# Transposing the f16 halves of ctx by DMA instead of by TensorE, in a cross-attention and FFN kernel

## The chip, the cores and the metric

One Trainium2 chip, one core. The metric is the device time of one execution in microseconds. Three runs of the kernel before took 2619.84, 2614.34 and 2614.78 us, median 2614.78.

## The reference

For each of 16 batches, x is [256, 2048] and ctx is [256, 2048], both f32.

```python
def attn(q, k, v, Wq, Wk, Wv, Wo, bo, g):     # q = layernorm(x), k = v = ctx
    qh = (Wq q) in 8 heads of 64;  kh = (Wk k);  vh = (Wv v)
    qh = softmax(qh, over the 64 of a head) * 64**-0.5
    kh = softmax(kh, over the 2048 columns)
    context = einsum('bhdn,bhen->bhde', kh, vh)
    out = Wo einsum('bhde,bhdn->bhen', context, qh) + bo
    return out / max(norm over the 256, 1e-12) * g * 256**0.5
x = x + attn(layernorm(x), ctx, ctx, ...)
x = x + ffn(layernorm(x))     # top 2 of 8 experts, each a rank-64 pair lora_A, lora_B
```

The kernel does not form vh. As context = kh vh^T = kh ctx^T Wv^T, it first contracts ctx with the softmaxed kh over the 2048 columns. TensorE contracts over partitions, so both are needed with the 2048 columns on the partitions, that is transposed: `ct` from ctx, `kt` from kh.

## The kernel before, in words

Every f32 operand of a large matmul is split in an f16 high part and an f16 low part; `mac3` (L817) multiplies high by high, high by low and low by high. `opnd` holds the two halves of ctx, later of the normalised x, as [128, 2 halves, 2 row blocks c, 2048]. `ct` is [128, 2 halves, 16 column blocks n, 256]; the same bytes (`ct_m`) later hold `kc`, `bd` and `mm` of the same batch.

The kernel runs in 17 turns, written out by hand per engine (`turns`, L233): turn t does the attention of batch t (called a) and, beside it, the tail of the attention and the FFN of batch t - 1 (called f). The first turn has no f, the last has no a. On TensorE a turn is, in this order:

- `k_tile` 0 to 10 (L873, loop L976), six matmuls of 512 columns each; between them the norms of f (`spread_norms`, `squared_norms`), after each odd tile a group `ct_blocks` (L895) of eight 128x128 transpositions of `opnd` into PSUM bank `tp` 0, from tile 7 on `kt_blocks` (L910), and after tile 10 `z2_blocks(f, 0)`, which waits for `z2_ready`.
- eight steps u (L1002): `k_tile` 11 + u and its `ct_blocks`, a wait for `zt_done`, `z2_blocks(f, u + 1)`, `project` (L945) and `kt_blocks`.
- the contraction of ct with kt (L1026), 96 matmuls, into `kc`.
- 20 steps of the Q part with the second half of the FFN of f, then the out tiles, the last of which ends with `out_ready` at 8.

ScalarE copies each PSUM result: `k_copy` (L414), `ct_copy` (L418), `kt_high`, `z2_high`, and `exp_k` once for every four K tiles. VectorE takes the maxima (`max_k`), the low halves (`low`, L541), the statistics of f (`stats2`, `mean_rstd`, with a power on GpSimd, `rstd`) and the rows of z2 (`z2_rows`, L631), in a fixed order. In the first turn the splitting of the weights (`split_weight`) stands in the place of f's work.

SyncE issues all DMAs in one order: per turn the next ctx (when `z1_split` says that `opnd` and `stage` are free), the output of f, the residual x, and then the next x into `stage` once the next ctx has been split (`ctx_split`), near the end of the turn.

Of the kernel before, what the change touches and what calls it, by code (L numbers as in the profile page):

```python
# [22 lines left out]
F32, F16, U32 = mybir.dt.float32, mybir.dt.float16, mybir.dt.uint32  # L23
ALU = mybir.AluOpType
ACT = mybir.ActivationFunctionType
X = mybir.AxisListType.X

P = 128
HI, LO = 0, 1
# [20 lines left out]
KT_LAG = 7  # L50
MERGE_AT = 11
# [24 lines left out]
def build(nc, x, ctx, wqT, wkT, wvT, woT, bo, g, gateT, aT, bT, out):  # L76
    B, DIM, N = x.shape
    HID = HEADS * DH
    CC = DIM // P
# [12 lines left out]
    with es:  # L92
# [3 lines left out]
        def sem(name):  # L96
            return es.enter_context(nc.semaphore(name))
# [105 lines left out]
        k_ready, k_copied = sem("k_ready"), sem("k_copied")  # L203
        k_max, k_exp = sem("k_max"), sem("k_exp")
        kmx_done = sem("kmx_done")
        ct_ready, ct_done = sem("ct_ready"), sem("ct_done")
        kt_ready, kt_hi, kt_done = sem("kt_ready"), sem("kt_hi"), sem("kt_done")
        st1_done, mv1_done, rs1_done = sem("st1_done"), sem("mv1_done"), sem("rs1_done")
        z1_f, z1_hi, z1_split = sem("z1_f"), sem("z1_hi"), sem("z1_split")
# [47 lines left out]
        @block.sync  # L257
        def _(sp):
            def load_x(a):
                for c in range(CC):  # L260

                    sp.wait_ge(ctx_split, a.at(2, c + 1))
                    sp.dma_start(stage[:, c, :], x_v[a.index, :, c, :]).then_inc(x_in[c], 16)


            for nb in range(NB):
                cols = slice(nb * 512, nb * 512 + 512)
                if nb < NB - 1:
                    sp.dma_start(stage[:, :, cols], c_v[0, :, :, cols]).then_inc(first_in[nb], 16)
                else:  # L270
                    for c in range(CC):
                        sp.dma_start(stage[:, c, cols], c_v[0, :, c, cols]).then_inc(ctx_in[c], 16)
                if nb == 0:
                    sp.dma_start(raw_w[:, 0, :], wkT).then_inc(w_in[0], 16)
            for i, w in ((1, wqT), (2, wvT), (3, woT)):
                sp.dma_start(raw_w[:, i, :], w).then_inc(w_in[i], 16)
            for dst, src in ((wg_raw[:, :, :], gateT), (bo_c[:, :], bo), (g_c[:, :], g)):
                sp.dma_start(dst, src).then_inc(s_in, 16)
            load_x(Turn(None, 0))
            sp.dma_start(raw_a, aT).then_inc(a_in, 16)  # L280
            for i in range(2):
                sp.dma_start(raw_b[i], bT[:, i * 4096:(i + 1) * 4096]).then_inc(b_in[i], 16)

            def body(a, f, more):
                if more:
                    for c in range(CC):

                        sp.wait_ge(z1_split, a.at(2, c + 1))
                        sp.dma_start(stage[:, c, :], c_v[a.next.index, :, c, :]).then_inc(ctx_in[c], 16)
                for c in range(CC):  # L290
                    for h in range(2):
                        cols = slice(h * (N // 2), (h + 1) * (N // 2))
                        if f:

                            sp.wait_ge(fin_done, f.at(8, 4 * c + 2 * h + 2))
                            sp.dma_start(o_v[f.index, :, c, cols], xres[:, c, cols]).then_inc(out_done[c][h], 16)
                for c in range(CC):
                    for h in range(2):
                        cols = slice(h * (N // 2), (h + 1) * (N // 2))
                        if f:  # L300

                            sp.wait_ge(out_done[c][h], f.at(16, 16))
                        elif c + h == 0:

                            sp.wait_ge(w_lo, W_PARTS)
                        if a:
                            sp.dma_start(xres[:, c, cols], x_v[a.index, :, c, cols]).then_inc(res_in[h], 16)
                if more:
                    load_x(a.next)

            turns(sp, body)


# [56 lines left out]
        def _(act):  # L370
# [44 lines left out]
                act.wait_ge(k_ready, a.at(16, i + 1))  # L415
                nc.scalar.activation(ke[:, i % 8, :], k_bank(i), ACT.Copy, scale=1.0 / (S_C * S_W)).then_inc(k_copied, 1)  # L416

            def ct_copy(a, m):  # L418
                act.wait_ge(ct_ready, a.at(8, m + 1))
                src = tp[:, 0, :].bitcast(F16).rearrange("p (h n c) -> p h n c", h=2, n=2)  # L420
                nc.scalar.activation(ct[:, :, 2 * m:2 * m + 2, :], src, ACT.Copy).then_inc(ct_done, 1)

            def z2_high(f, gr):
                act.wait_ge(zt_ready, f.at(8, gr + 1))
                if gr >= 2:
# [18 lines left out]
            def body(a, f, more):  # L444

                for i in range(MERGE_AT if a else 0):
                    k_copy(a, i)
                    if i % 2:
                        ct_copy(a, i // 2)
                    if i == 5:  # L450
                        exp_k(a, i // 4 - 1)
                    if f and i == MERGE_AT - 1:
                        z2_high(f, 0)
                    if i >= KT_LAG:
                        kt_high(a, f, i - KT_LAG)
                    if i == MERGE_AT - 1:
                        exp_k(a, 1)
# [3 lines left out]
                for u in range(GROUPS):  # L461
                    i = MERGE_AT + u
                    if a and i < KTILES:
                        k_copy(a, i)
                        if i % 2:
                            ct_copy(a, i // 2)
                        if i % 4 == 1:
                            exp_k(a, i // 4 - 1)
                    elif a and i == KTILES:
                        exp_k(a, 3)  # L470
                    if f and u + 1 < GROUPS:
                        z2_high(f, u + 1)
                    for kg in KT_AT[u] if a else []:
                        kt_high(a, f, kg)
                    if not f:
                        split_weight(u + 1)

                if a:

                    act.wait_ge(ct_ready, a.at(8, 8))  # L480
                    for c in range(CC):
                        act.wait_ge(z1_f, a.at(2, c + 1))
                        nc.scalar.activation(opnd[:, HI, c, :], stage[:, c, :], ACT.Copy, scale=S_Z).then_inc(z1_hi, 1)
# [332 lines left out]
        def _(pe):  # L816
# [75 lines left out]
                                c == 0, c == CC - 1)  # L892
                last.then_inc(k_ready, 1)

            def ct_blocks(a, f, m):  # L895

                if m:
                    pe.wait_ge(ct_done, a.at(8, m))
                if f and 2 * m > MERGE_AT:
                    pe.wait_ge(kt_done, a.at(16, KT_AT[2 * m - MERGE_AT][-1] + 1))  # L900
                dst = tp[:, 0, :].bitcast(F16).rearrange("p (h n c) -> p h n c", h=2, n=2)
                for h in range(2):
                    for q in range(2):
                        for c in range(CC):
                            n = 2 * m + q
                            last = nc.tensor.transpose(dst[:, h, q, c * P:(c + 1) * P],
                                                       opnd[:, h, c, n * P:(n + 1) * P], ident16[:, :])
                last.then_inc(ct_ready, 1)

            def kt_blocks(a, f, kg):  # L910
                j, t = kg // 4, kg % 4
                if t == 0:
                    pe.wait_ge(k_exp, a.at(4, j + 1))
                if not f:
                    if kg > 2:
                        pe.wait_ge(kt_done, a.at(16, kg - 2))
                elif kg in (1, 2):

                    pe.wait_ge(t_done, f.at(8, 4 + 2 * kg))
                elif kg in (3, 12):  # L920

                    pe.wait_ge(k_copied, a.at(16, 10 if kg == 3 else 15))
                elif kg > 12:
                    pe.wait_ge(kt_done, a.at(16, kg - 1))
                elif kg > 3:

                    m = min((kg + KT_LAG + 1) // 2, NT // 2) if kg < 8 else (7 if kg == 8 else 8)
                    pe.wait_ge(ct_done, a.at(8, m))
                    if kg > 4:
                        pe.wait_ge(kt_done, a.at(16, kg))  # L930
                for q in range(4):
                    n = 4 * t + q
                    last = nc.tensor.transpose(kt_bank(f, kg)[:, q * P:(q + 1) * P],  # L933
                                               kraw[:, j % 2, n * P:(n + 1) * P], ident[:, :])
                last.then_inc(kt_ready, 1)
# [38 lines left out]
            def body(a, f, more):  # L974

                for i in range(MERGE_AT if a else 0):  # L976
# [4 lines left out]
                        squared_norms(f, None, 3)  # L981
                    if f and i == 2:
                        spread_norms(f, 3)
                    if i % 2:
                        ct_blocks(a, f, i // 2)
                    if f and i == MERGE_AT - 1:

                        pe.wait_ge(kt_done, a.at(16, 1))
# [13 lines left out]
                for u in range(GROUPS):  # L1002
                    i = MERGE_AT + u
                    if a and i < KTILES:
                        k_tile(a, f, i)
                        if i % 2:
                            ct_blocks(a, f, i // 2)
                    if f:

                        pe.wait_ge(zt_done, f.at(8, u + 1))  # L1010
# [10 lines left out]

                if a:
                    pe.wait_ge(k_copied, a.at(16, 16))
                    pe.wait_ge(ct_done, a.at(8, 8))
                    pe.wait_ge(kt_done, a.at(16, 16))
                    for n in range(NT):  # L1026
                        for c in range(CC):
# [137 lines left out]
```

## Time and profile before

| | |
|---|---|
| median of three runs | 2614.78 us |
| span of the profiled execution, first to last instruction | 2613.2 us |
| mean granted TensorE clock | 0.991 |
| busy: PE, VectorE (DVE), ScalarE (ACT), GpSimd (POOL) | 2531.3, 1792.7, 1526.1, 530.0 us |
| DMA moved | 147.41 MB, mean 56 GB/s |

The result lists times of whole executions and, for the profiled one, only its span; the difference of the span to the median, 1.6 us, stands for what lies around it. The busy time of PE counts each matmul with a modelled end, so that overlapping ones fill the time between their starts. PE's pace is read from the starts of following matmuls. A time in brackets in a row of a timeline is the idle time of the engine ahead of the instruction, with what ended it.

### The profile page before, as it was taken

How to read it: one execution, taken by the hardware profiler on the slowest of the kernel's cores; microseconds unless marked ns; L12 is line 12 of the kernel's file. 1: busy time of each engine (PE TensorE's matmuls, PEld its weight loads, DVE VectorE, ACT ScalarE, POOL GpSimd, SP SyncE). 2: the span in 40 equal slices, each digit the busy share in tenths (PEclk: the TensorE clock that was granted, in tenths of full speed). 3: DMA queues.
4: the chain of work that ended last, by engine and by line, in shares of the span. 5: the costliest groups of instructions: out<-in, count | busy, mean ns of one | idle time of the engine just before them, and what ended most of it. 6: DMA issues, size and time to landing. Idle time of an engine off the chain costs nothing.

```text
span 2613.2 us, 42240 instructions
## 1 busy us (share of the span) xinstructions
PE 2531.3 (97%) x15296; PEld 1423.1 (54%) x15296; DVE 1792.7 (69%) x3445; ACT 1526.1 (58%) x3649; POOL 530.0 (20%) x432
## 2 busy tenths in 40 slices
PE   6899999999999999999999999999999999999988
PEld 3455555555555555555555555555555555555544
DVE  7866767677576766767667676775767667676662
ACT  7765647656465564655646575564665646656450
POOL 0221302223031220302213022130312203122130
PEclk8999999999999999999999999999999999999998
DMA  5101202012020120201112020120201202012010
GB/s 227 65 33 41 90 33 92 7 49 82 33 97 1 57 74 33 98 3 61 67 41 89 33 73 26 45 85 33 97 1 49 82 33 98 1 57 73 9 57 33
DMA packets 30071, 147.41 MB, mean 56 GB/s; under 512 B 3536, under 2 KB 3664, under 8 KB 21584
## 3 DMA queue, kind: packets, MB, share of 16 engines
q1 hardware_dynamic: 29904, 144.78, 15.0%
q8 instruction: 153, 2.51, 0.4%
q14 instruction: 14, 0.11, 0.0%
HBM read 111.22 MB, written 33.55 MB: 55 GB/s over the span
## 4 chain that ended last, share of the span: by engine, by line
issue 65%; POOL 16%; PE 14%; DVE 3%; ACT 1%; POOLq 0%; DMA 0%; DVEq 0%; ACTq 0%
POOL ke L341 9%; POOL xres L363 5%; PE ps L819 3%; PE ps L820 3%; PE ps L821 3%; POOL rno L357 1%; PE ps L969 1%; PE ps L963 1%; PE ps L964 1%; POOL rs L352 1%; PE tp L1092 1%; PE tp L933 0%; DVE kq L541 0%; PE tp L941 0%; DVE kmx L579 0%
## 5 line engine op out<-in xcount | busy, mean ns | idle before, releaser
L508 ACT ACTIVATE ke<-ps,nqm 128x64 f32<-128x64 f32 x2048 | 445.5, 338 | 79.0 <-DVE nqm L759 78.5
L341 POOL TENSOR_TENSOR ke<-ke,qrcp 128x512 f32<-128x512 f32 x256 | 286.1, 1118 | 842.7 <-DVE qrcp L770 842.7
L819 PE MATMUL ps<-kq,ct_m 128*128 128x512 f16 x1024 | 389.1, 380 | 9.5 <-DVE kq L541 7.6
L820 PE MATMUL ps<-kq,ct_m 128*128 128x512 f16 x1024 | 389.2, 380 | 0.0
L821 PE MATMUL ps<-kq,ct_m 128*128 128x512 f16 x1024 | 389.0, 380 | 0.0
L541 DVE SCALAR_TENSOR_TENSOR kq<-tp,kq 128x512 f16<-128x512 f32 x427 | 289.8, 679 | 140.9 <-ACT kq L411 103.4
L520 ACT ACTIVATE kq<-tp 128x512 f16<-128x512 f32 x256 | 156.2, 610 | 177.1 <-PE tp L1092 177.1
L416 ACT ACTIVATE ke<-ps 128x512 f32<-128x512 f32 x256 | 152.1, 602 | 178.1 <-PE ps L821 178.1
L579 DVE TENSOR_REDUCE kmx<-ke 128x1 f32<-128x512 f32 x256 | 174.3, 681 | 96.7 <-ACT ke L416 82.9
L755 DVE TENSOR_REDUCE nqm<-ps 128x8 f32<-128x512 f32 x256 | 176.3, 689 | 81.8 <-PE ps L821 76.7
L819 PE MATMUL ps<-opnd,wk 128*128 128x512 f16 x512 | 194.7, 380 | 19.4 <-ACT ke L441 10.6
L819 PE MATMUL ps<-wb,zt 128*128 128x512 f16 x512 | 194.3, 379 | 0.6 <-DVE zt L541 0.6
L819 PE MATMUL ps<-wq,opnd 128*128 128x512 f16 x512 | 194.6, 380 | 0.0
L820 PE MATMUL ps<-wq,opnd 128*128 128x512 f16 x512 | 194.6, 380 | 0.0
L821 PE MATMUL ps<-wq,opnd 128*128 128x512 f16 x512 | 194.6, 380 | 0.0
L820 PE MATMUL ps<-opnd,wk 128*128 128x512 f16 x512 | 194.6, 380 | 0.0
L821 PE MATMUL ps<-opnd,wk 128*128 128x512 f16 x512 | 194.5, 380 | 0.0
L963 PE MATMUL ps<-wa,zt 128*128 128x512 f16 x512 | 194.4, 380 | 0.0
L964 PE MATMUL ps<-wa,zt 128*128 128x512 f16 x512 | 194.4, 380 | 0.0
L820 PE MATMUL ps<-wb,zt 128*128 128x512 f16 x512 | 194.3, 379 | 0.0
L821 PE MATMUL ps<-wb,zt 128*128 128x512 f16 x512 | 194.2, 379 | 0.0
L969 PE MATMUL ps<-wa,zt 128*128 128x512 f16 x512 | 193.3, 377 | 0.0
(138 smaller groups left out, 4843.8 us busy)
## 6 DMA issues: line engine op xcount, KB each, us to landing
stage<-in_x SPq DMA_DIRECT2D x32, 1024.0 KB, 5.7
xres<-in_x SPq DMA_DIRECT2D x64, 512.0 KB, 6.7
out<-xres SPq DMA_DIRECT2D x64, 512.0 KB, 2.7
stage<-in_ctx SPq DMA_DIRECT2D x30, 1024.0 KB, 5.0
wb<-in_aT SPq DMA_DIRECT2D x1, 4096.0 KB, 17.7
yz<-in_bT SPq DMA_DIRECT2D x1, 2048.0 KB, 22.1
xres<-in_bT SPq DMA_DIRECT2D x1, 2048.0 KB, 26.2
stage<-in_ctx SPq DMA_DIRECT2D x3, 512.0 KB, 6.6
```

The lines of the kernel that those rows point to most:

```text
L341: nc.gpsimd.tensor_tensor(e, e, r, ALU.mult).then_inc(q_nrm, 1)
L508: last = nc.scalar.activation(ke[:, (s - 1) % 8, cols], ps[:, Q_RING[(s - 1) % 3], cols], ACT.Exp, bias=nqm[:, (s - 1) % 4, h:h + 1], scal ...
L520: nc.scalar.activation(qn[:, HI, :, i * P:(i + 1) * P], tp[:, i % 2, :].rearrange("p (j n) -> p j n", j=HC), ACT.Copy, scale=S_Q).then_inc ...
L541: return nc.vector.scalar_tensor_tensor(out=out_, in0=raw, scalar=scale, in1=high, op0=ALU.mult, op1=ALU.subtract)
L579: nc.vector.reduce_max(kmx[:, i // 4, i % 4:i % 4 + 1], ke[:, i % 8, :], X).then_inc(kmx_done, 1)
L755: nc.vector.tensor_reduce(nqm[:, s % 4, :], ps[:, Q_RING[s % 3], :].rearrange("p (h d) -> p h d", h=HEADS), X, ALU.max, negate=True).then_ ...
L819: nc.tensor.matmul(acc, l_hi, r_hi, start=first, stop=False)
L820: nc.tensor.matmul(acc, l_hi, r_lo, start=False, stop=False)
L821: return nc.tensor.matmul(acc, l_lo, r_hi, start=False, stop=last)
L963: nc.tensor.matmul(ranks, z_hi, wa[:, HI, n, :], start=first, stop=False)
L964: nc.tensor.matmul(ranks, z_hi, wa[:, LO, n, :], start=False, stop=False)
L969: nc.tensor.matmul(ranks, z_lo, wa[:, HI, n, :], start=False, stop=final)
```

## The change

SyncE gets a function `turn_ctx`, called at the top of its body in every turn with a batch a. It waits until both halves of ctx are split and until the out tiles of f are done with `ct_m`, and then issues four DMA transpositions, one for each half and row block, from `opnd` straight into `ct`. `ct_blocks` and `ct_copy` go, with all their calls and the waits for `ct_done` and `ct_ready`; the contraction on TensorE and the first overwriting of `opnd` on ScalarE wait for the count `ct_in` of the DMAs.

```diff
+            def turn_ctx(a, f):
+                sp.wait_ge(ctx_split, a.at(2, 2))
+                if f:
+                    sp.wait_ge(out_ready, f.at(8, 8))
+                else:
+                    sp.wait_ge(first_split, NB - 1)
+                sp.sem_inc(ct_free, 1)
+                for c in range(CC):
+                    for h in (HI, LO):
+                        sp.dma_start_transpose(ct[:, h, :, c * P:(c + 1) * P], opnd[:, h, c, :]).then_inc(ct_in, 16)
+
             def body(a, f, more):
+                if a:
+                    turn_ctx(a, f)
...
-            def ct_copy(a, m):
-                act.wait_ge(ct_ready, a.at(8, m + 1))
-                src = tp[:, 0, :].bitcast(F16).rearrange("p (h n c) -> p h n c", h=2, n=2)
-                nc.scalar.activation(ct[:, :, 2 * m:2 * m + 2, :], src, ACT.Copy).then_inc(ct_done, 1)
...
-                    act.wait_ge(ct_ready, a.at(8, 8))
+                    act.wait_ge(ct_in, a.at(64, 64))
...
-            def ct_blocks(a, f, m):
-                if m:
-                    pe.wait_ge(ct_done, a.at(8, m))
-                if f and 2 * m > MERGE_AT:
-                    pe.wait_ge(kt_done, a.at(16, KT_AT[2 * m - MERGE_AT][-1] + 1))
-                ...
-                last.then_inc(ct_ready, 1)
...
-                elif kg > 3:
-                    m = min((kg + KT_LAG + 1) // 2, NT // 2) if kg < 8 else (7 if kg == 8 else 8)
-                    pe.wait_ge(ct_done, a.at(8, m))
-                    if kg > 4:
-                        pe.wait_ge(kt_done, a.at(16, kg))
+                elif kg > 4:
+                    pe.wait_ge(kt_done, a.at(16, kg))
...
-                    pe.wait_ge(ct_done, a.at(8, 8))
+                    pe.wait_ge(ct_in, a.at(64, 64))
```

## Rows read from the trace of the kernel before

**Rows 1.** the page's busy time, share of the span and instructions of each engine.

```profile
PE 2531.3 (97%) x15296; PEld 1423.1 (54%) x15296; DVE 1792.7 (69%) x3445; ACT 1526.1 (58%) x3649; POOL 530.0 (20%) x432
```

**Rows 2.** the waits of PE: us in total, times, longest.

```profile
PE tp L941 <- DVE zt L541: 8.4, 16, 1.4
PE ps L819 <- DVE kq L541: 7.6, 1, 7.6
...
PE tp L906 <- DVE kq L541: 3.1, 15, 0.2
```

**Rows 3.** by stretches: length, PE PEld DVE ACT POOL busy, PEclk, DMA share, GB/s.

```profile
1104.76:1127.81 23.05, 22.48 (x157) 13.84 (x157) 20.06 (x38) 16.82 (x24) 8.94 (x6) 1.00 0.01 1
1127.81:1150.00 22.19, 21.86 (x157) 12.76 (x158) 11.79 (x20) 12.13 (x20) 0.00 (x0) 1.00 0.00 1
```

**Rows 4.** one line's instructions, L906 and L421: ns min/median/max, first and last start.

```profile
L906 PE MATMUL tp<-ident,opnd x1024: 216/219/219, 12.9 to 2422.0; 128*128 128x128 f16 x171
...
L421 ACT ACTIVATE ct_m<-tp x128: 1018/1021/1129, 13.6 to 2422.3; 128x1024 f16<-128x1024 f16 x128
```

**Rows 5.** timeline of PE, end of the first stretch: start, us, instruction.

```profile
1126.72 0.61 PE L906 MATMUL tp<-ident,opnd 128*128 128x128 f16 x8
1127.81 0.66 PE L941 MATMUL tp<-ident,yz 128*128 128x128 f32 x4 [0.47 <-DVE zt L541]
```

**Rows 6.** timeline of PE, second stretch.

```profile
1137.97 0.61 PE L906 MATMUL tp<-ident,opnd 128*128 128x128 f16 x8
1138.42 0.61 PE L941 MATMUL tp<-ident,yz 128*128 128x128 f32 x4
...
1148.30 0.38 PE L821 MATMUL ps<-opnd,wk 128*128 128x512 f16 x1
1148.51 0.38 PE L819 MATMUL ps<-opnd,wk 128*128 128x512 f16 x1
...
1149.53 0.61 PE L906 MATMUL tp<-ident,opnd 128*128 128x128 f16 x8 [0.21 <-DVE kq L541]
1149.97 0.61 PE L941 MATMUL tp<-ident,yz 128*128 128x128 f32 x4
```

**Rows 7.** timeline of VectorE, first stretch.

```profile
1106.89 0.69 DVE L579 TENSOR_REDUCE kmx<-ke 128x1 f32<-128x512 f32 x1 [1.98 <-ACT ke L416]
...
1119.60 0.69 DVE L579 TENSOR_REDUCE kmx<-ke 128x1 f32<-128x512 f32 x1 [0.91 <-POOL rs L352]
...
1122.84 1.34 DVE L632 TENSOR_SCALAR yz<-xres,mv,rs 128x2048 f32<-128x2048 f32 x1
...
1127.07 0.68 DVE L541 SCALAR_TENSOR_TENSOR zt<-tp,zt 128x512 f16<-128x512 f32 x1
```

**Rows 8.** timelines (SyncE's queue, PE), DMA queue, and DMA issues with us to landing.

```profile
1087.33 3.78 SPq L263 DMA_DIRECT2D stage<-in_x  x2
...
1102.71 0.95 PE L836 MATMUL ps<-ones,ke 128*128 128x1 f32 x8
...
1166.31 0.38 PE L819 MATMUL ps<-kq,ct_m 128*128 128x512 f16 x1
...
q1 hardware_dynamic: 29904, 144.78, 15.0%
...
stage<-in_x SPq DMA_DIRECT2D x32, 1024.0 KB, 5.7
```

**Rows 9.** first turn: timelines of VectorE and PE, and the table by stretches.

```profile
16.80 0.69 DVE L579 TENSOR_REDUCE kmx<-ke 128x1 f32<-128x512 f32 x1 [0.61 <-ACT ke L416]
...
39.91 0.66 PE L933 MATMUL ps<-ident,ke 128*128 128x128 f32 x4 [1.83 <-ACT ke L404]
...
37.90:45.60 7.70, 4.23 (x32) 2.72 (x30) 7.00 (x11) 7.45 (x13) 0.00 (x0) 1.00 0.11 46
45.60:49.50 3.90, 0.04 (x1) 0.00 (x0) 3.87 (x6) 3.90 (x5) 0.00 (x0) 0.56 0.01 2
60.70:67.50 6.80, 6.79 (x19) 2.50 (x20) 5.87 (x9) 1.15 (x1) 0.71 (x1) 0.57 0.00 0
```

More of the change, by code:

```diff
@@ L205, in build @@
         kmx_done = sem("kmx_done")
-        ct_ready, ct_done = sem("ct_ready"), sem("ct_done")
+        ct_free, ct_in = sem("ct_free"), sem("ct_in")
         kt_ready, kt_hi, kt_done = sem("kt_ready"), sem("kt_hi"), sem("kt_done")
@@ L447, in body @@
                     k_copy(a, i)
-                    if i % 2:
-                        ct_copy(a, i // 2)
                     if i == 5:
@@ L464, in body @@
                         k_copy(a, i)
-                        if i % 2:
-                            ct_copy(a, i // 2)
                         if i % 4 == 1:
@@ L893, in k_tile @@
                 last.then_inc(k_ready, 1)
-            def ct_blocks(a, f, m):
-                if m:
-                    pe.wait_ge(ct_done, a.at(8, m))
-                if f and 2 * m > MERGE_AT:
-                    pe.wait_ge(kt_done, a.at(16, KT_AT[2 * m - MERGE_AT][-1] + 1))
[L901 to L907, printed above, removed]
-                last.then_inc(ct_ready, 1)
             def kt_blocks(a, f, kg):
@@ L983, in body @@
                         spread_norms(f, 3)
-                    if i % 2:
-                        ct_blocks(a, f, i // 2)
                     if f and i == MERGE_AT - 1:
@@ L1005, in body @@
                         k_tile(a, f, i)
-                        if i % 2:
-                            ct_blocks(a, f, i // 2)
                     if f:
```

## The prediction

> **What bounds the kernel now.** I read the share of busy time first: TensorE (PE) is busy 97% of the span, every other engine 69% or less [rows 1]. The waits of PE come next [rows 2]: they add up to some tens of microseconds in 2613, so PE is fed nearly everywhere and a PE instruction taken away is worth its pace, as long as nothing else is late behind it. The table by stretches shows where that condition is thin [rows 3]. In the first stretch of a steady turn (1104.76 to 1127.81, the first twelve K tiles with the tail of the batch before) VectorE is busy 20.06 of 23.05 us. In the next one it is busy 11.79 of 22.19 us. The timelines of PE [rows 5, 6] and VectorE [rows 7] then say which engine ends which wait.
>
> **What the change removes.** 1024 PE transpositions (128 groups of eight, eight groups a batch) and 128 ScalarE copies of 1021 ns [rows 4]. A matmul's listed duration is not its pace: one group occupies PE from 1137.97 to 1138.42, 0.45 us for eight [rows 6]. At full worth that is 8 x 0.45 = 3.6 us a turn, 57.6 us over 16 turns. I don't expect full worth.
>
> First stretch of a steady turn, six of the eight groups (m = 0 to 5). In its code the stretch ends with PE waiting for zt_done, the low half of the first z2 pair, and PE already waits there: the sixth group starts at 1126.72, would end at 1127.17, and the next PE instruction starts at 1127.81 [rows 5], released by VectorE (16 such waits, [rows 2]). VectorE's own order up to that instruction is fixed: it starts at 1106.89, when the first K tile has been copied, and runs without a break to the z2 instruction at 1127.07, apart from 0.91 us for GpSimd's reciprocal root [rows 7]. That root and all that VectorE does lie on a chain that holds no ct group: the first K tile stands before the first group. So zt_done comes at the same distance from the start of the turn as now, and PE gets there 6 x 0.45 = 2.7 us earlier and waits: gain 0. The wait will stand in two places. PE reaches z2_blocks(0) after eleven K tiles and must wait for z2_ready, the second z2 row pass, which VectorE starts at 1122.84 and which takes 1.3 us: counted forward by the pace of the tiles PE arrives about 1122.3, so some 1.9 us of idle up to 1124.2. It then does two groups of transpositions and one K tile, to about 1126.4, and waits 1.4 us more for 1127.81. Bounds of this term: 0, and the whole 2.7 us a turn if VectorE could follow; I take 0, because the rows show no gap in VectorE that an earlier PE could close.
>
> Second stretch, groups 6 and 7. Here PE has no waits but one, and VectorE and ScalarE are idle nearly half the time [rows 3]. Group 6 gives its 0.45 us. Group 7 gives 0.45 us and also its wait: the K tile before it has its fourth matmul at 1148.51, two more follow at the pace of 0.21 to 0.22 us that the starts 1148.30 and 1148.51 show, so PE is through at about 1149.16, but the group starts at 1149.53, after VectorE has released bank tp 0 [rows 6]. What stands next, z2_blocks, uses the other bank and is released earlier. That gives 1149.97 - 1149.16 = 0.81 us, with a lower bound of 0.45. Per steady turn 0.45 + 0.81 = 1.26 us, times 15 = 18.9 us. The wait of kt_blocks on ct_done goes with it; what is late next there is kt_done of the group before, which in this stretch is more than 1 us ahead of PE.
>
> First turn (no batch before it, weights being split). Its second half is held by ScalarE and VectorE: 7.45 and 7.00 busy of 7.70 us, then 3.90 and 3.87 of 3.90 [rows 9], and PE starts the contraction after waiting 7.6 us for VectorE [rows 2]. There the ScalarE copies count: eight at 1.02 us would be 8.2 us if all lay on the chain; three lie in the part where ScalarE never rests, and VectorE has only slightly less work. I take 2.5 us, between 0 and 8.2. The last turn has no ctx: 0.
>
> **What it adds.** Four DMA transpositions a batch, 512 KB each, issued by SyncE after out_ready of the batch before (its last out tile ends shortly before the 1102.71 instruction) and needed at the contraction that starts at 1166.31 [rows 8]: 63 us of room, in which DMA moves almost nothing (share 0.01 and 0.00 in [rows 3]). The trace of before holds no DMA transposition, so its cost is bounded. From below: 2 MB at the time of the x loads, 1024 KB landing in 5.7 us [rows 8], 11.4 us. From above: each source row of a 128-column block is a piece of 256 B, 4 x 128 x 16 = 8192 pieces; the mean packet of this trace, which is much larger, takes 0.150 x 16 x 2613.2 / 29904 = 0.21 us of one engine [rows 8]; 8192 x 0.21 / 16 = 107 us. I take a value near the lower end, 10 to 25 us, as a small packet should not cost what one of nearly 5 KB does. Then it is hidden with 40 us to spare, cost 0; beyond 63 us every microsecond costs one in each of 15 turns. Queued behind the new wait on SyncE are the next ctx load, the output stores and the residual loads; the first of them is due 70 us later (the x loads of this turn went at 1087.33, ahead of it), so nothing waits. In the first turn the transpositions queue behind the weights, of which nearly nothing is left to move after 37.9 (DMA share 0.11 up to 45.6), and are needed about 58, shortly before today's 60.70 [rows 9]: with 10 to 17 us they are in time, with 25 they take back up to 5 us once.
>
> Here the pages disagree. The Trainium skill, "DMA: Bandwidth & Descriptors", § Latency and other measured facts, gives 261 GB/s for a DMA transposition, an estimate of 8 us for the 2 MB of a batch: hidden. The Trainium skill, "VectorE: DVE Perf Modes", § The three transpose paths, gives 1309 ns for one 128x128 block; 64 of them in a row would be an estimate of 84 us, late by 21 us a turn, which is rival B below and would end at about 2615 + 15 x 21 - 21 = 2909. No row here shows either.
>
> **Sum.** 18.9 + 2.5 = 21.4 us, against the span of 2613.2 us: 2591.8. The span lies 1.6 us below the median of the runs (2614.78), so I forecast 2593.4 us.
>
> **Rivals.**
> A: the clock of PE falls in the new idle. For it: in the first turn the granted clock is 1.00 through 37.9 to 45.6, where PE is busy only 4.23 of 7.70 us, and it falls to the lower level in 45.6 to 49.5 (mean 0.56) [rows 9]; new idle of 1.9 + 1.4 us within 5.5 us, with transpositions between, is in the neighbourhood. Against: at 39.91 PE resumed at full clock after 1.83 us of idle [rows 9]. Price: after the pause that ends at 60.70 the mean granted clock is 0.57 over 6.8 us [rows 9], that is some 5.8 us at 1.2 GHz instead of 2.4, a loss of 2.9 us; some 1.4 us of that would fall into idle here, so 1.5 to 2.9 us a turn in up to 15 turns, 22 to 43 us, against a gain of 21: from 2594 to 2615, up to 2636. It ends slower once it strikes nearly every turn at more than 1.4 us. I put it at 2620 when it decides.
> B: the transpositions are late. Decides from 63 us a batch; at the upper bound 107 - 63 = 44 us in each of 15 turns, 2615 + 660 - 21 = 3254. Against: the packet time used is that of far larger packets.
> C: full worth. If VectorE's order is not what ends the first stretch, 57.6 us go, and the wait of 0.4 us a turn too: about 2553. Against: 16 waits for zt [rows 2] and the unbroken chain [rows 7].
> D: nothing to be seen: DMA writes into SBUF slow the engines beside them by as much as is saved, 1.3 us a turn. Against: a maximum on VectorE takes 0.69 us at 16.80, under the loads of the start [rows 9], and 0.69 at 1106.89 with DMA at rest [rows 7]. 2615.
>
> **How the numbers follow.** Forecast (gain of 12 to 30 us) 0.66; A 0.15, a third of it slower than before, a third about equal, a third a smaller gain; B 0.07; C or part of it 0.08; D 0.04. A measurement of this kernel can tell 0.2%, 5.2 us, from no change. Faster by more than that: 0.66 + 0.08 + 0.05 = 0.79. Within: 0.04 + 0.05 = 0.09. Slower: 0.07 + 0.05 = 0.12. The range runs from 2572 (half of C's extra gain) to 2612 (A where it nearly eats the gain).
>
> **What would show it.** PE's wait before the first L941 of a turn split in two, about 3.3 us in sum; the VectorE instructions up to there at unchanged distances; groups 6 and 7 gone with 0.8 us at the second; period of a turn 1.3 us shorter; DMA share up right after the last out tile for 10 to 25 us and no engine waiting on ct_in; granted clock 1.00 throughout the steady turns. The forecast is wrong if the first stretch itself gets shorter, if the clock falls, or if PE or ScalarE wait for the DMA.

## The result: 13 us slower, and the profile after

The kernel after takes 2627.7 us (median of five runs, 2624.07 to 2636.47) against 2614.78 us of before (two more runs, 2614.65 and 2617.47, leave its median where it was); the ratio is 1.0047, with a 95% interval of 1.0032 to 1.0063. The forecast was 2593.4 us with a range of 2572 to 2612. The direction is wrong, and the time lies outside the range.

The page of the kernel after: busy times, the granted clock in 40 slices, the hardware DMA queue and the instruction queue.

```profile
PE 2498.0 (95%) x14272; PEld 1373.9 (52%) x14272; DVE 1793.3 (68%) x3445; ACT 1412.2 (54%) x3521; POOL 529.8 (20%) x432
...
PEclk8999999999999999999999999999999999999998
...
q1 hardware_dynamic: 163024, 178.35, 22.9%
q8 instruction: 147, 2.41, 0.4%
```

PE has 33 us less to do than in [rows 1], and the span is still 13.5 us longer, 2626.7 against 2613.2. So PE waits some 47 us more. The waits of PE (us in total, times, longest) say where:

```profile
PE ps L827 <- issue: 25.2, 13, 2.6
PE tp L929 <- DVE yz L638: 23.8, 16, 9.3
PE tp L929 <- DVE zt L547: 19.1, 16, 1.4
```

The second and third line are the two gaps that the prediction placed ahead of and behind `z2_blocks(f, 0)`. In the kernel before, the line for zt has 8.4 us [rows 2], and the one for yz is a single wait in the last turn, which stands in the 23.8 us too:

```profile
PE tp L941 <- DVE yz L632: 9.3, 1, 9.3
```

The first line is new: 13 waits, 25.2 us, and they are put down to "issue", which means that the engine waited for nothing that the profile shows. In the timeline of PE in a steady turn (a time in brackets is the idle time ahead of the row):

```profile
1105.05 0.39 PE L825 MATMUL ps<-opnd,wk 128*128 128x512 f16 x1 [0.61 <-ACT ke L451]
...
1107.00 0.38 PE L826 MATMUL ps<-opnd,wk 128*128 128x512 f16 x1
1108.70 0.38 PE L827 MATMUL ps<-opnd,wk 128*128 128x512 f16 x1 [1.32 <-issue]
...
1126.01 0.65 PE L929 MATMUL tp<-ident,yz 128*128 128x128 f32 x4 [1.53 <-DVE yz L638]
...
1127.15 0.38 PE L826 MATMUL ps<-opnd,wk 128*128 128x512 f16 x1
...
1129.58 0.66 PE L929 MATMUL tp<-ident,yz 128*128 128x128 f32 x4 [1.19 <-DVE zt L547]
```

K tile 0 begins at 1105.05 and K tile 1 at 1106.79; the second matmul of K tile 1 starts at 1107.00, and the third comes 1.70 us later instead of 0.22. That is 1.48 us lost where the profile books 1.32 as idle, because the modelled end of a matmul covers the first 0.16. The other rows are the predicted ones: 1.53 us of idle ahead of the first `z2_blocks` (predicted 1.9) and 1.19 ahead of the second (predicted 1.4), where [rows 5] had only 0.47.

VectorE in the same stretch:

```profile
1107.18 0.69 DVE L585 TENSOR_REDUCE kmx<-ke 128x1 f32<-128x512 f32 x1 [1.50 <-ACT ke L431]
...
1110.55 0.16 DVE L605 TENSOR_SCALAR ssq<-ps 128x4 f32<-128x4 f32 x1 [1.37 <-PE ps L842]
...
1121.37 0.69 DVE L585 TENSOR_REDUCE kmx<-ke 128x1 f32<-128x512 f32 x1 [0.91 <-POOL rs L367]
...
1124.62 1.34 DVE L638 TENSOR_SCALAR yz<-xres,mv,rs 128x2048 f32<-128x2048 f32 x1
...
1128.84 0.68 DVE L547 SCALAR_TENSOR_TENSOR zt<-tp,zt 128x512 f16<-128x512 f32 x1
```

In [rows 7] VectorE went from its first maximum at 1106.89 to the z2 instruction at 1127.07, 20.18 us. Here it goes from 1107.18 to 1128.84, 21.66 us. The 1.48 us more are exactly PE's pause: the norm instruction at 1110.55 needs the matmuls behind it (L842) and waits 1.37 us. So the pause stands ahead of the chain that ends the stretch, and nothing hides it.

The transpositions themselves: the DMA issue by line (median us from issue to landing), and the table by stretches (length, busy times, granted clock, DMA share, GB/s).

```profile
ct_m<-opnd SPq DMA_TRANSPOSE x64, 5.4
```

```profile
1103.76:1117.00 13.24, 11.28 (x63) 6.24 (x63) 9.27 (x18) 4.75 (x9) 7.99 (x5) 1.00 1.12 161
1270.00:1290.00 20.00, 19.44 (x93) 10.91 (x92) 16.50 (x31) 10.36 (x18) 6.40 (x4) 0.85 0.27 51
1291.70:1300.00 8.30, 8.28 (x58) 4.90 (x59) 4.61 (x8) 3.59 (x8) 0.00 (x0) 1.00 0.01 2
```

All four are moved between 1103.76, the first issue, and about 1117, 13 us at a mean of 161 GB/s, and PE or ScalarE never wait for them: the contraction starts 50 us later. The stretch 1270 to 1290 has a mean granted clock of 0.85. In the steady turns of before the clock was 1.00 throughout; here it falls to 1.2 GHz eight times, 44 us in all, each time 0.2 to 2.1 us behind the end of one of the 13 pauses, never in the gaps around z2.

### The profile page after: what moved, and what is told of

It is laid out like the page before. It is cut to its first block, busy times and chain, and to the rows that moved or that the text cites. A ratio compares the mean times of both kernels' runs of the same rounds, so it can differ in the third digit from the quotient of the medians.

```text
span 2626.7 us, 39967 instructions
## 1 busy us (share of the span) xinstructions
PE 2498.0 (95%) x14272; PEld 1373.9 (52%) x14272; DVE 1793.3 (68%) x3445; ACT 1412.2 (54%) x3521; POOL 529.8 (20%) x432
## 4 chain that ended last, share of the span: by engine, by line
issue 65%; POOL 16%; PE 14%; DVE 3%; ACT 1%; POOLq 0%; DMA 0%; DVEq 0%; ACTq 0%
POOL ke L356 9%; POOL xres L378 5%; PE ps L825 3%; PE ps L826 3%; PE ps L827 3%; POOL rno L372 1%; PE ps L957 1%; PE ps L951 1%; PE ps L952 1%; POOL rs L367 1%; PE tp L1076 1%; PE tp L921 0%; PE tp L929 0%; DVE kq L547 0%; DVE kmx L585 0%
## 5 line engine op out<-in xcount | busy, mean ns | idle before, releaser
L825 PE MATMUL ps<-kq,ct_m 128*128 128x512 f16 x1024 | 388.6, 380 | 9.4 <-DVE kq L547 7.5
L827 PE MATMUL ps<-opnd,wk 128*128 128x512 f16 x512 | 200.4, 391 | 25.2 <-issue 25.2
L825 PE MATMUL ps<-opnd,wk 128*128 128x512 f16 x512 | 200.8, 392 | 19.8 <-ACT ke L451 11.0
L826 PE MATMUL ps<-opnd,wk 128*128 128x512 f16 x512 | 200.7, 392 | 0.0
L825 PE MATMUL ps<-wb,zt 128*128 128x512 f16 x512 | 194.8, 380 | 0.6 <-DVE zt L547 0.6
L825 PE MATMUL ps<-wq,opnd 128*128 128x512 f16 x512 | 194.0, 379 | 0.0
```

The source lines that it names most:

```text
L825: nc.tensor.matmul(acc, l_hi, r_hi, start=first, stop=False)
L826: nc.tensor.matmul(acc, l_hi, r_lo, start=False, stop=False)
L827: return nc.tensor.matmul(acc, l_lo, r_hi, start=False, stop=last)
```

## The experiments

Every ratio below is against runs of the kernel before that were made beside that experiment. Their medians are 2617.03 us (the first four experiments), 2615.55 us (the two with 60 instructions, the one with 128, and the kernel after written out) and 2616.37 us (the other three), so a ratio is not exactly the quotient with 2614.78.

Three theories stood against each other. **Fetch behind DMA traffic**: PE's next instructions are late because their fetch shares the DMA engines with the transpositions. **Place in the code**: the change takes 128 transposition instructions (64, each with its weight load) out of the first turn, which stands ahead of the loop, so that the loop head now lies elsewhere in the pieces in which code is fetched, and a piece ends just behind it. **Shared operand**: PE's read of `opnd` is held by the transposition's. For the first two spoke that there were 13 pauses, which is the number of jumps back in a loop of 14 turns, always at the same instruction, and that the turns entered without a jump had none. The trace also records the packets of the instruction queue (16,384 bytes each). Their starts and ends against PE's restart, on the page's time axis:

```
turn    fetch packet starts   ends      PE resumes   behind the end
at 945       945.17           946.13     947.54         1.41
at 1105     1106.38          1107.35    1108.70         1.35
at 1590     1589.89          1590.83    1592.34         1.51
```

The expectations below say 1.0 to 1.2 us, which was read 0.33 us short; all 13 pauses end 1.2 to 1.6 us behind a packet's end. The same records show where the traffic acts. In the kernel before, the next packet behind a jump starts 0.4 to 0.6 us after K tile 0 does; in the kernel after it is 1.25 to 2.5 us, and then takes 0.9 to 1.0 us, no longer than before (0.9 to 1.4). The fetch begins late; it is not itself slow.

### Transpositions later

```diff
                 else:
                     sp.wait_ge(first_split, NB - 1)
+                if f:
+                    sp.wait_ge(k_ready, a.at(16, 7))
```

> The kernel after, with the four DMA transpositions of a turn issued only when seven K tiles of that turn are done (about 10 us later), so that none is in flight when TensorE (PE) jumps back to the head of its loop; PE's program is the same instruction for instruction. In the kernel after, PE stands still for 1.2 to 2.6 us at the third matmul of K tile 1 in 13 turns, which are the turns entered by a jump back, and the pause ends 1.0 to 1.2 us after an instruction-fetch packet of 16 KB. Theory 'fetch behind transpositions': the pause is gone, seven falls of the clock go mostly too, 2592 to 2598 us. Rival 'place in the code' (the fetch is late whatever the DMAs do, because the chunk boundary now lies just behind the loop head): 13 pauses stay at the same instruction, 2622 to 2630 us. Rival 'shared operand' (PE's read of opnd is held by the transposition's read): the pauses move to later K tiles.

Measured: 2604.74 us, ratio 0.9954 (0.9937 to 0.9971). Waits of PE, its timeline, and SyncE's:

```profile
PE ps L829 <- issue: 8.7, 13, 1.0
...
1095.56 0.38 PE L828 MATMUL ps<-opnd,wk 128*128 128x512 f16 x1
1096.97 0.38 PE L829 MATMUL ps<-opnd,wk 128*128 128x512 f16 x1 [1.03 <-issue]
...
1106.07 4.65 SPq L297 DMA_TRANSPOSE ct_m<-opnd  x2
```

The time lies between the two ranges: neither theory had it whole. The transpositions now start 9 us behind the pause, the pause is shorter (8.7 us in sum instead of 25.2), no fall of the clock is left in the steady turns, and the kernel is faster than before. But 13 pauses remain at the same instruction. The pause did not move to later K tiles, where the transpositions now run, which is against the shared operand.

### No transpositions after the first turn

```diff
-                if a:
+                if a and not f:
                     turn_ctx(a, f)
...
+                    lt = wb[:, :, 0:2, :].rearrange("p h a (m c) -> p h (a m) c", c=DIM) if f else ct
```

From the second turn on the contraction reads a constant, `wb`, in place of `ct`, so this kernel leaves out that part of the output; the number and shapes of its matmuls are the same.

> The kernel after without the transpositions of turns 1 to 15 (only those of the first turn are left; from the second turn on the contraction reads a finite constant tile in place of ct, so that part of the output is not computed). PE's program is otherwise the same. It measures the removal alone. 'Fetch behind transpositions' and 'shared operand': no pause, 18.9 us of the steady turns and some 2 to 5 of the first gained, 2590 to 2596 us. 'Place in the code': 13 pauses of 1 to 2.6 us stay at K tile 1, 2615 to 2630 us.

Measured: 2605.93 us, ratio 0.9957 (0.9941 to 0.9974), which is the same as with the late transpositions and in neither range: the pauses stay, but shorter than expected, 0.4 to 1.0 us.

```profile
PE ps L827 <- issue: 9.9, 13, 1.0
```

So 9.9 us in 13 pauses stay with no transposition at all. Counted with the 0.16 us that the profile covers, that is 12.0 us that come with no transposition in flight; the kernel after has 25.2 + 13 x 0.16 = 27.3 us, so the transpositions in flight add 15.3 us.

### Plain copies in place of the transpositions

```diff
-sp.dma_start_transpose(ct[:, h, :, c * P:(c + 1) * P], opnd[:, h, c, :])
+sp.dma_start(ct_m[:, (2 * c + h) * N:(2 * c + h + 1) * N], opnd[:, h, c, :])
```

> The kernel after with plain DMA copies of the same four 512 KB pieces from opnd to the bytes of ct, at the same place (the contraction then multiplies untransposed data). 'Fetch behind transpositions' in the form that any DMA traffic on the engines delays the fetch: pauses as long as the copies' queue at the time of the fetch, up to 2 us. In the form that only transpositions do, by their many small packets: no pause, near 2595 us. 'Shared operand': a pause too, if any read of opnd holds PE. 'Place in the code': 13 pauses at K tile 1 as in the kernel after.

Measured, in a single run: 2624.48 us. Waits of PE and the mean clock:

```profile
PE ps L827 <- issue: 24.4, 13, 2.5
...
core 0: 2622.6 us, clock 0.986
```

Plain copies of the same bytes lengthen the 13 pauses as much as transpositions do (24.4 against 25.2 us). It is the traffic that counts, not the crossing of rows and columns. Nor is it the number of packets: the copies move in 512 packets of 4096 bytes and are done 7.2 us after the first has started, the transpositions in 8192 of 256 bytes, in 10.7 to 12.0 us.

### TensorE transpositions, all in the first stretch

```diff
+CT_AT = {1: 0, 3: 1, 4: 2, 5: 3, 6: 4, 8: 5, 9: 6, 11: 7}
...
-                    if i % 2:
-                        ct_blocks(a, f, i // 2)
+                    if i in CT_AT:
+                        ct_blocks(a, f, CT_AT[i])
```

> The kernel before, transpositions on TensorE kept, with its eight groups of a turn after K tiles 1, 3, 4, 5, 6, 8, 9 and 11 instead of 1, 3, ... 15, so that all stand in the stretch which VectorE ends; the ScalarE copies move with them. If that stretch is held by VectorE, as the prediction has it, PE has about 0.6 us of room there and the move gives 0.45 + 0.81 us at the end and takes 0.9 - 0.6 back: 0.8 to 1.1 us a turn, 12 to 17 us, 2598 to 2603 us. If PE holds the stretch, it is no gain but the 0.37 us wait: 2609 to 2615 us.

Measured: 2611.03 us, ratio 0.9977 (0.9967 to 0.9986): 6 us less than the runs beside it. The time lies in the range of the second case, a stretch that PE holds.

```profile
PE tp L932 <- ACT ct_m L422: 8.0, 15, 0.6
PE tp L940 <- DVE zt L542: 1.4, 1, 1.4
...
1125.68 0.66 PE L932 MATMUL tp<-ident,ke 128*128 128x128 f32 x4 [0.53 <-ACT ct_m L422]
```

The group after tile 11 now stands right ahead of the first `kt_blocks` that reuses its bank, which waits for all eight copies here, and PE waits 0.53 us a turn for ScalarE's copy, a wait that I had not counted. 15 x 0.53 = 8 us is what the gain lacks of the middle of what I expected. Of the 16 waits for zt only one is left, so PE now reaches that point behind VectorE: two groups (0.90 us) and the new wait (0.53) are more than the 0.47 us of idle that stood there. The account is 1.26 - (0.90 + 0.53 - 0.47) = 0.30 us a turn, an estimate of 4.5 us in 15 turns. The room in the first stretch is real but small; the run doesn't show that all eight groups would be free in it.

### Sixty instructions ahead of the loop

```diff
             pe.wait_ge(consts2, 1)
+            for _ in range(30):
+                nc.tensor.matmul(ps[:, PAIR[1], 0:1], ident16[:, :], ident16[:, 0:1], start=True, stop=True)
```

> The kernel after with 30 one-column f16 matmuls ahead of TensorE's (PE's) first K tile, in the time in which PE waits for its first operands. With their weight loads they are 60 more instructions ahead of the loop, so the boundary of the fetched pieces of 16 KB (256 instructions, if one takes 64 B), which by the theory 'place in the code' lies some 35 instructions behind the loop head, moves to some 25 instructions ahead of it and the next one to 230 behind. Place in the code: the pauses at K tile 1 go (they were 0.3 to 1.0 us without transpositions in flight and 1.2 to 2.6 us with them), and with them the falls of the clock: 2590 to 2596 us, if nothing else waits for the fetch. Rival 'any fetch behind a jump is late under DMA traffic': pauses of about 1.5 us appear elsewhere in the first K tiles, 2615 to 2630 us.

Measured: 2595.18 us, ratio 0.9914 (0.9898 to 0.9931), in the first range, 32 us below the kernel after by work added to it. Waits of PE, its timeline, and SyncE's queue:

```profile
PE tp L931 <- DVE yz L638: 32.0, 16, 9.3
PE tp L931 <- DVE zt L547: 19.1, 16, 1.4
PE ps L825 <- ACT ke L451: 12.0, 13, 1.2
...
940.63 0.38 PE L826 MATMUL ps<-opnd,wk 128*128 128x512 f16 x1
940.85 0.38 PE L827 MATMUL ps<-opnd,wk 128*128 128x512 f16 x1
...
937.33 10.46 SPq L295 DMA_TRANSPOSE ct_m<-opnd  x4
```

No wait for issue of PE's matmuls is left, although four transpositions are in flight from 937.33 when the third matmul of K tile 1 starts at 940.85, on its pace. The rival (pauses elsewhere under traffic) falls. The packet behind K tile 0 is as late here as in the kernel after (1.4 to 2.4 us), but its instructions are not needed so soon. The wait at K tile 0 (L825) stays; it is taken up below with the written-out turns.

> The transpositions ten microseconds later, as in the late kernel, and the 60 instructions ahead of the loop. Place in the code: the 13 pauses of 0.3 to 1.0 us that the late kernel still had at K tile 1 go, 13 x 0.83 = 11 us below its 2603: 2589 to 2595 us. Rival (the pauses belong to the jump, not to the place): still 2600 to 2606 us, with the pauses at another instruction.

The same 60 instructions in the late kernel: 2592.5 us, ratio 0.9912 (0.9896 to 0.9929), in the first range. It lies 12 us below the late kernel (11 us, if each is taken against the runs of before beside it), as place in the code says.

### The same pause in the kernel before

The loop of 30 with 64 in its place, in the kernel before: 128 instructions, as many as the change removes ahead of the loop.

> The kernel before with 64 such matmuls, 128 instructions, ahead of the loop: as many as the change takes out of the first turn, so that the loop head stands in its 16 KB piece where the kernel after has it. No DMA is added. Place in the code: 13 pauses of 0.3 to 1.0 us at K tile 1, on the chain that VectorE ends, 8 to 12 us more: 2622 to 2628 us. Rival (the pauses come from the changed work, not from the place): no pause, 2613 to 2617 us.

Measured: 2626.01 us, ratio 1.0033 (1.0022 to 1.0045).

```profile
PE ps L821 <- issue: 10.4, 13, 1.0
...
952.22 0.38 PE L821 MATMUL ps<-opnd,wk 128*128 128x512 f16 x1 [0.95 <-issue]
```

This is the cleanest run of the study. With no DMA added and no work changed in its turns, the kernel before gets 13 pauses at the third matmul of K tile 1, 10.4 us booked, 12.5 with the covered part. Its median is 10.5 us above the runs of before beside it, and its profiled span 12.1 us above that of before. It also shows that the padding is no remedy by itself: the same loop of matmuls at the same place makes one kernel faster and the other slower.

### Turns written out

```diff
-            with eng.Fori(0, B - 2) as i:
-                body(Turn(i, 1), Turn(i, 0), True)
+            for i in range(B - 2):
+                body(Turn(None, i + 1), Turn(None, i), True)
```

> The kernel after with its 14 middle turns written out one after the other on every engine, so that no engine jumps back; transpositions at their first place. Both fetch theories: no pause at K tile 1 as the next piece is fetched ahead, 2590 to 2598 us, less some tenths a turn for the jump itself. Rival 'transpositions delay the fetch wherever it falls': pauses at a different K tile in each turn, where a piece boundary meets the transpositions, 2600 to 2620 us.

The kernel after, written out: 2577.91 us, ratio 0.9854 (0.9838 to 0.9871). Of two following turns, the two waits around z2:

```profile
952.61 0.63 PE L929 MATMUL tp<-ident,yz 128*128 128x128 f32 x4 [1.50 <-DVE yz L638]
...
956.09 0.66 PE L929 MATMUL tp<-ident,yz 128*128 128x128 f32 x4 [1.12 <-DVE zt L547]
...
1109.64 0.63 PE L929 MATMUL tp<-ident,yz 128*128 128x128 f32 x4 [1.50 <-DVE yz L638]
...
1113.12 0.66 PE L929 MATMUL tp<-ident,yz 128*128 128x128 f32 x4 [1.12 <-DVE zt L547]
```

There is no wait for issue, and the turn is 1113.12 - 956.09 = 157.03 us long. It is faster than I expected (2590 to 2598), because each jump had cost more than the pause: K tile 0 behind a jump starts late as well. These are PE's waits at its first matmul, in the kernel before and in the kernel after:

```profile
PE ps L819 <- ACT ke L441: 10.6, 13, 1.1
...
PE ps L825 <- ACT ke L451: 11.0, 13, 1.2
```

The profile puts them down to ScalarE's last copy of the turn before. But there are 13 of them, one per jump, written out neither kernel has one, and each ends 1.6 to 1.8 us behind the end of a packet of the instruction queue, in the kernel before as well.

> The kernel before with its 14 middle turns written out, the control of the unrolled kernel after. If all that separates the two kernels beside the removed work is the fetch behind the jump, the unrolled pair must differ by the forecast's own sum, 1.3 us in each of 15 turns and 3.3 us in the first (as the trace of after shows), 21 to 24 us: 2599 to 2603 us here, where the unrolled kernel after took 2578. If written-out turns help only the changed kernel, 2612 to 2616 us.

The kernel before, written out: 2604.96 us, ratio 0.996 (0.9946 to 0.9974).

```profile
1121.50 0.66 PE L941 MATMUL tp<-ident,yz 128*128 128x128 f32 x4 [0.36 <-DVE zt L541]
...
1280.01 0.66 PE L941 MATMUL tp<-ident,yz 128*128 128x128 f32 x4 [0.36 <-DVE zt L541]
```

Its turn is 1280.01 - 1121.50 = 158.51 us. Without a jump the change alone is worth 27 us: 2604.96 against 2577.91 (26 us against 2578.65, the next run, which was made beside it). I had expected 2599 to 2603 us and a difference of 21 to 24; the turn of the kernel before gets 0.66 us shorter, so its jumps cost it something too, but less than I thought.

> The unrolled kernel after with the transpositions after K tile 6 instead of at the start of the turn. If transpositions in flight cost PE nothing where no jump stands, the same as the unrolled kernel after within 2 us, 2576 to 2580 us. If they still delay something at the start of a turn, 5 us or more below it.

Late transpositions in the written-out kernel: 2578.65 us, ratio 0.9855 (0.9839 to 0.9872), no different from the early ones, as expected. Where there is no jump, transpositions in flight cost nothing that these runs can tell.

> The unrolled kernel before with its TensorE (PE) groups after K tiles 1, 3, 4, 5, 6, 8, 9 and 11. In its rolled form that order gained 6 us of the 12 to 17 expected; if the moved groups are free but for PE's 0.6 us of room, it lies 6 to 12 us below the unrolled kernel before and 12 or more above the unrolled kernel after, 2590 to 2596 us. If the rest of the expected gain was lost to the jump, 2585 to 2589 us.

The rearranged TensorE transpositions, written out: 2601.64 us, ratio 0.9944 (0.9927 to 0.996), 3 us below the written-out kernel before, less than the 6 to 12 expected, and above the range. PE's wait for ScalarE's copy is there in 15 turns (8.1 us), so this order loses most of what it gains, as in the rolled kernel.

### All of it side by side

The mean turn is taken over 12 steady turns, from PE's wait for zt in one to the same wait in the last; the pauses are PE's matmul waits put down to issue. Falls of the clock are counted in the 13 turns that are entered by a jump, and in the same turns where nothing jumps.

| kernel | us | ratio | mean turn | pauses, us | falls of the clock in steady turns |
|---|---|---|---|---|---|
| before | 2614.78 | 1 | 159.17 | 0 | 0 |
| after | 2627.70 | 1.0047 | 160.76 | 25.2 | 8 |
| transpositions late | 2604.74 | 0.9954 | 158.74 | 8.7 | 0 |
| none after the first turn | 2605.93 | 0.9957 | 158.89 | 9.9 | 0 |
| plain copies | 2624.48 | one run | 160.38 | 24.4 | 7 |
| after, 60 instructions ahead | 2595.18 | 0.9914 | 158.09 | 0 | 1 |
| late, 60 instructions ahead | 2592.50 | 0.9912 | 157.94 | 0 | 0 |
| before, 128 instructions ahead | 2626.01 | 1.0033 | 160.01 | 10.4 | 0 |
| before, its transpositions in the first stretch | 2611.03 | 0.9977 | | 0 | 1 |
| after, written out | 2577.91 | 0.9854 | 157.02 | 0 | 0 |
| before, written out | 2604.96 | 0.9960 | 158.52 | 0 | 0 |
| late, written out | 2578.65 | 0.9855 | 157.02 | 0 | 0 |
| before, in the first stretch, written out | 2601.64 | 0.9944 | | 0 | 0 |

## Why the prediction was wrong

**The first stretch, gain 0: right.** VectorE's order ends it. Its distances are unchanged but for the pause, and PE waits in the two places named, for 1.53 + 1.19 us (1.9 + 1.4 were forecast).

**The second stretch, 1.26 us a turn: right.** The trace of the kernel after shows it by itself. From its zt wait at 1129.58 it is 20.90 us to the last pair of z2 and 37.17 us to the contraction:

```profile
1150.48 0.60 PE L929 MATMUL tp<-ident,yz 128*128 128x128 f32 x4
...
1166.75 0.38 PE L825 MATMUL ps<-kq,ct_m 128*128 128x512 f16 x1
```

In the kernel before these are 22.16 us (1127.81 to 1149.97) and 38.50 us (to 1166.31), so 1.26 and 1.33 us more. Turn 15 stands behind the loop and is entered without a jump in both kernels; from wait for zt to wait for zt it is 158.35 us before and 157.03 us after. Where the pauses are gone the mean turn falls from 159.17 to 157.94, by 1.23 us. In the written-out pair it is 1.50.

**The first turn, 2.5 us: near.** PE's contraction started at 60.70 in [rows 9]'s turn and starts 3.3 us earlier here:

```profile
57.42 0.59 PE L825 MATMUL ps<-kq,ct_m 128*128 128x512 f16 x1 [7.53 <-DVE kq L547]
...
15.99 33.26 SPq L295 DMA_TRANSPOSE ct_m<-opnd  x4
```

The four transpositions hold SyncE for 33 us there, behind the weights, and are still in time.

**The DMA's own time, 10 to 25 us and hidden: right.** It is 13 us. The two pages of the Trainium skill quoted in the prediction gave an estimate of 8 us (261 GB/s) and one of 84 us (64 blocks in a row); the measurement decides, 161 GB/s, nearer to the first. Rival B did not happen.

**The sum was right for this change and wrong for this program.** The late kernel with the 60 instructions takes 2592.5 us where 2593.4 was forecast. That it meets the forecast to 0.9 us is in part luck. Its span is 24.6 us below before: 19.2 us in the 15 periods between the waits for zt (forecast 18.9), 3.5 up to the contraction of the first turn (forecast 2.5), 2.5 from there to the first wait for zt, and 0.6 lost at the end. The 2.5 us are in no term of the sum; in the profile of before the clock is at 1.2 GHz for 6.8 us more there than in this one. The kernel also keeps the 13 waits at K tile 0, as before has them.

**The step that failed** is in the part on what the change adds: "Queued behind the new wait on SyncE are the next ctx load, the output stores and the residual loads; the first of them is due 70 us later (...), so nothing waits." It asks only for DMAs that the kernel issues. The packets of the instruction queue are due at the start of the turn, where PE has just jumped, and with the transpositions issued there they start 0.8 to 2 us later than before. A term for instructions was missing altogether, on both sides: the removal was counted as time on PE and not as 128 instructions less ahead of a loop. Measured, between the kernel after and the late one with 60 instructions (spans of the two profiles 2626.7 and 2588.6, 38.1 us; the medians are 35.2 us apart):

- place in the code, 12.0 us: 13 pauses that come with no DMA added (no transposition after the first turn; the kernel before with 128 more instructions, 12.5 us);
- transpositions in flight at that fetch, 15.3 us: shown by sending them later, by leaving them out, and equally by plain copies;
- the falls of the clock, 11.4 us. A turn of the kernel after, from one wait for zt to the next, less its wait at K tile 0 and its booked pause, is 157.20 us in the five turns without a fall, 159.24 in the five with a fall of 6.8 us and 157.59 in the three with one of 3.4 us. So a long fall costs 2.04 us and a short one 0.39, 5 x 2.04 + 3 x 0.39 = 11.4 us.

With 0.5 us less of waits at K tile 0 (11.0 against 11.5) this is 38.2 us, against the 38.1 measured. The rows of two following turns, one without a fall (159.13 us) and one with a long one (162.14 us):

```profile
970.45 0.66 PE L929 MATMUL tp<-ident,yz 128*128 128x128 f32 x4 [1.19 <-DVE zt L547]
...
1264.41 0.39 PE L825 MATMUL ps<-opnd,wk 128*128 128x512 f16 x1 [0.84 <-ACT ke L451]
...
1268.80 0.45 PE L827 MATMUL ps<-opnd,wk 128*128 128x512 f16 x1 [2.05 <-issue]
...
1291.72 0.66 PE L929 MATMUL tp<-ident,yz 128*128 128x128 f32 x4 [1.19 <-DVE zt L547]
```

159.13 - 0.61 - 1.32 = 157.20 and 162.14 - 0.84 - 2.05 = 159.25. All eight falls stand behind pauses of 2.03 us or more, the five pauses of 1.67 us or less have none. In the kernel with plain copies the order is less clean: its seven falls stand behind pauses of 1.67 to 2.52 us, and pauses of 1.71 to 1.89 us pass without one. The falls go with the pauses, but for one fall at a turn's start in the kernel after with 60 instructions, behind a wait of 1.22 us at K tile 0. That the pause causes them is argued from this order and from the runs in which both are gone, not tested by itself.

**Rival A, the clock, was half right**: it fell, for the long falls at a price of the size worked out (2.04 us, forecast 1.5 to 2.9), but in eight turns of 15, and not in the gaps around z2, which stand in every kernel after without a fall. **Rival D** had traffic slow the engines beside it by as much as is saved. The saving was in part eaten by traffic, but through the fetch and not by slowing the engines' work: in the written-out kernel the same traffic costs nothing that can be told (2577.91 and 2578.65 us).

The rule was to be had. The Trainium skill, "Runtime: NRT & Kernel Launch", § Instruction fetch mechanics, says that "Branching breaks sequential prefetch", that a jump to a page outside the window has to wait for its fetch by DMA, and that pieces are 16 KiB or 256 instructions. The runs agree: packets of 16,384 bytes, pauses only behind jumps, gone with 60 instructions of padding, and the written-out turns gain 10 us even for the kernel before (2614.78 to 2604.96). The same section calls the cost of crossing a piece boundary mostly hidden. Right behind a jump it is not: 0.8 to 1.0 us each with quiet DMA engines and 2.1 us with busy ones, means over 13 jumps.

What stays open: where exactly the boundary lies was not read from the code, only moved; one padding of 60 was tried, so that it is a good place is shown and that it is the best is not. The jump's remaining cost (157.94 against 157.02 us a turn) is of the size of the wait at K tile 0 (11.5 us in 13 jumps, 0.9 each); that this wait is the fetch of the loop head is argued from its fixed distance to a packet's end and not tested, and how much of it is the jump itself the runs don't say. Why the fetch starts late under traffic, they don't say either.

## What to carry to other kernels

In this kernel, taking instructions out ahead of a loop, or putting some in, moved the loop head in the pieces in which code is fetched, and that alone was worth 11 to 12 us either way. Before a result of a few tenths of a per cent is credited to the work changed, look for waits of the busiest engine put down to "issue" that recur once per jump at one instruction, and pad the code or write the loop out to see what they hide. A DMA put at the start of a loop's turn competes with the fetch behind the jump; issued 9 us behind the pause it cost no more than no DMA at all (2604.74 and 2605.93 us). And of work taken from a 97% busy engine only that part counts which does not stand in a stretch that another engine ends, here two groups of eight.

## What the runs showed of the hardware

- A fetched piece of code is a packet of 16,384 bytes. Where PE waited for one, it took 0.9 to 1.5 us and PE resumed 1.2 to 1.6 us after its end (65 pauses in five kernels).
- A pause of PE for such a piece just behind a jump lasts 0.5 to 1.2 us with quiet DMA engines, and 1.3 to 2.8 us while 2 MB of SBUF-to-SBUF traffic is in flight, plain or transposed (the 0.16 us counted in that the profile covers). The packet then starts late, 1.25 to 2.5 us after K tile 0 where it was 0.4 to 1.1, and takes no longer.
- Four DMA transpositions of 512 KB f16, SBUF to SBUF, take 13 us from the first issue, a mean of 161 GB/s, in packets of 256 bytes, and hold SyncE's queue for 10.2 us (kernel after, turn at 1105). They took nothing from the engines' own pace: written out, the turn is 157.02 us with them early or late.
